# Another order of the copy, the exponential and the product with V, and new slots for the side steps

### What does this kernel compute?

```python
# L0: a stencil on each 256x256 sheet
f = relu(f + (-grad(A*f) + 0.5*grad2(B*f)) * dt)
# L1: adapter with an expert chosen per sequence
h = gelu(x @ down_W.T + down_b)
h = h @ expert_W[id].T + expert_b[id] + domain_emb[id]
x = layernorm(h @ up_W.T + up_b + x) * ln_gamma + ln_beta
# L2: two modulated layers, norms over the whole sheet
y = silu(scale * norm2d(x) + shift) @ W_in + b_in
x = silu(scale * norm2d(y) + shift) @ W_out + b_out + x
# L3: attention, 16 heads of 16, then a feed-forward of 1024
z = layernorm(x) * (1 + scale3) + shift3
q, k, v = z @ Wq + bq, z @ Wk + bk, z @ Wv + bv
s = q @ k.T / 4 + attention_bias          # 16 x 16 x 256 x 256
p = softmax(where(mask, -inf, s))
x = z + (p @ v) @ Wo + bo
x = x + gelu2(layernorm(x) * g2 + beta2) @ W1 ... @ W2 + b2
```

### Which lines change?

In each slot ScalarE issues the exponentials of head n first and then the copy of the turned probabilities of head n-2; before, it was the other way round. TensorE issues the product with V of the batch that ends at head n-3 before it turns the probabilities of head n-2; before, after. The three tables of slots get other numbers for many steps. No instruction is added or removed by the code.

```diff
--- before.py
+++ after.py
@@ -67,36 +67,36 @@
 
 LAG_T, LAG_V = 2, 3
 SLOTS = HEADS
-AT = {"x4": (30, 40), "ctx_spread": (17, 39), "ctx": (20, 36), "ctx_scale": (20, 36), "wo": (21, 37), "x5": (21, 38),
-      "inv5": (30, 40), "hn": (22, 39), "hn_turn": (24, 40), "hT": (23, 40), "x5b": (31, 51),
+AT = {"x4": (21, 43), "ctx_spread": (16, 41), "ctx": (20, 36), "ctx_scale": (20, 36), "wo": (21, 37), "x5": (21, 38),
+      "inv5": (21, 43), "hn": (22, 39), "hn_turn": (24, 40), "hT": (23, 40), "x5b": (38, 49),
       "w1": ((25, 26, 28, 29), (41, 42, 43, 45)), "h1": ((25, 26, 28, 29), (41, 42, 43, 45)),
-      "ff": ((26, 28, 29, 30), (42, 43, 45, 46)), "w2": ((31, 33, 33, 34), (47, 48, 49, 51)), "out": (35, 51),
-      "store": (51, 51), "prods_p": (1, 14), "prods": (1, 13), "diffs": (2, 15), "edges": (3, 15), "l0": (4, 17),
-      "x1": (5, 18), "relu": (5, 18), "x1_turn": (6, 20), "x1T": (6, 20), "res1": (7, 29), "down": (8, 21),
-      "hid": (8, 21), "expert": (9, 22), "expT": (8, 21), "up": (9, 23), "xs": (9, 23), "inv0": (11, 31),
-      "x2": (10, 24), "stat0": (10, 25), "avg0": (11, 26), "var0": (11, 27), "inv1": (13, 32), "x2_turn": (12, 28),
-      "aff0": (12, 28), "x2b": (13, 35), "y0": (12, 28), "w_in": (13, 29), "z": (14, 31), "avg1": (16, 32),
-      "var1": (16, 32), "inv2": (16, 38), "aff1": (17, 33), "y1": (17, 33), "w_out": (19, 35), "x3": (19, 36),
-      "inv3": (27, 39), "xn3": (20, 37), "x3_turn": (21, 37), "x4T": (22, 37), "q": (24, 39), "qf": (23, 39),
+      "ff": ((26, 27, 29, 30), (42, 43, 45, 46)), "w2": ((31, 33, 33, 34), (47, 48, 49, 51)), "out": (35, 51),
+      "store": (46, 52), "prods_p": (1, 14), "prods": (1, 13), "diffs": (2, 15), "edges": (3, 15), "l0": (4, 17),
+      "x1": (5, 18), "relu": (5, 18), "x1_turn": (6, 20), "x1T": (6, 19), "res1": (12, 17), "down": (8, 21),
+      "hid": (8, 21), "expert": (9, 22), "expT": (8, 21), "up": (9, 23), "xs": (9, 23), "inv0": (13, 25),
+      "x2": (10, 24), "stat0": (10, 25), "avg0": (11, 27), "var0": (11, 28), "inv1": (13, 30), "x2_turn": (12, 28),
+      "aff0": (12, 28), "x2b": (13, 27), "y0": (12, 28), "w_in": (13, 29), "z": (14, 31), "avg1": (16, 32),
+      "var1": (16, 32), "inv2": (15, 38), "aff1": (17, 33), "y1": (17, 33), "w_out": (19, 35), "x3": (19, 36),
+      "inv3": (18, 41), "xn3": (20, 37), "x3_turn": (23, 37), "x4T": (22, 37), "q": (24, 39), "qf": (23, 39),
       "q_split": (25, 40), "q_out": (25, 42), "k": (25, 40), "kf": (25, 40), "k_split": (26, 41), "k_out": (26, 41),
-      "v": (28, 45), "V": (29, 46), "mask": (20, 2)}
-AT_FIRST = {"s_trig": (1, 1), "s_onehot": (2, 2), "s_grid": (1, 1), "s_h1": (2, 2), "s_h2": (4, 4), "s_h2t": (5, 5),
-            "s_sel": (2, 2), "s_cond": (8, 8), "s_condt": (10, 10), "s_mask": (18, 18), "s_rows": (15, 15),
-            "x4": (32, 43), "s_fill": (1, 1), "s_bq": (16, 16), "s_w2": (34, 34), "prods_p": (0, 11),
-            "prods": (2, 4), "diffs": (2, 12), "edges": (2, 13), "l0": (2, 18), "x1": (3, 17), "relu": (3, 14),
-            "x1_turn": (3, 20), "x1T": (6, 15), "res1": (0, 21), "down": (4, 20), "hid": (6, 15), "expert": (5, 20),
-            "expT": (7, 15), "up": (6, 21), "xs": (5, 19), "inv0": (1, 24), "x2": (8, 20), "stat0": (8, 21),
-            "avg0": (13, 24), "var0": (9, 28), "inv1": (8, 28), "x2_turn": (14, 28), "aff0": (10, 29),
-            "x2b": (4, 25), "y0": (7, 31), "w_in": (15, 29), "z": (12, 31), "avg1": (15, 33), "var1": (13, 32),
-            "inv2": (11, 35), "aff1": (13, 33), "y1": (7, 33), "w_out": (18, 35), "x3": (17, 36), "inv3": (15, 39),
-            "xn3": (17, 37), "x3_turn": (20, 37), "x4T": (20, 37), "q": (21, 38), "qf": (20, 38),
-            "q_split": (26, 40), "q_out": (21, 42), "k": (23, 40), "kf": (20, 40), "k_split": (26, 41),
-            "k_out": (29, 42), "v": (28, 45), "V": (30, 45)}
-AT_LAST = {"ctx_spread": (19, 39), "ctx": (20, 42), "ctx_scale": (20, 35), "wo": (21, 42), "x5": (21, 40),
-           "inv5": (30, 48), "hn": (23, 42), "hn_turn": (24, 46), "hT": (23, 38), "x5b": (46, 55),
-           "w1": ((25, 27, 28, 29), (48, 50, 50, 57)), "h1": ((25, 26, 28, 29), (39, 49, 53, 54)),
-           "ff": ((26, 28, 29, 30), (43, 56, 56, 58)), "w2": ((31, 38, 42, 45), (59, 59, 61, 63)), "out": (62, 66),
-           "store": (77, 78)}
+      "v": (28, 45), "V": (29, 47), "mask": (20, 2)}
+AT_FIRST = {"s_trig": (1, 1), "s_onehot": (2, 2), "s_grid": (1, 1), "s_h1": (1, 1), "s_h2": (5, 5), "s_h2t": (6, 6),
+            "s_sel": (2, 2), "s_cond": (10, 10), "s_condt": (11, 11), "s_mask": (23, 23), "s_rows": (16, 16),
+            "x4": (30, 44), "s_fill": (0, 0), "s_bq": (17, 17), "s_w2": (24, 24), "prods_p": (0, 12),
+            "prods": (1, 11), "diffs": (1, 13), "edges": (3, 14), "l0": (2, 18), "x1": (3, 21), "relu": (5, 16),
+            "x1_turn": (4, 19), "x1T": (6, 16), "res1": (0, 18), "down": (4, 21), "hid": (6, 16), "expert": (5, 21),
+            "expT": (6, 16), "up": (7, 23), "xs": (6, 24), "inv0": (3, 23), "x2": (6, 24), "stat0": (6, 27),
+            "avg0": (10, 24), "var0": (10, 29), "inv1": (9, 27), "x2_turn": (13, 24), "aff0": (10, 29),
+            "x2b": (4, 28), "y0": (8, 25), "w_in": (14, 29), "z": (14, 29), "avg1": (17, 31), "var1": (18, 30),
+            "inv2": (13, 37), "aff1": (20, 33), "y1": (10, 33), "w_out": (18, 35), "x3": (22, 36), "inv3": (14, 37),
+            "xn3": (22, 37), "x3_turn": (22, 37), "x4T": (18, 37), "q": (23, 38), "qf": (19, 38),
+            "q_split": (25, 40), "q_out": (24, 41), "k": (23, 40), "kf": (24, 40), "k_split": (26, 41),
+            "k_out": (24, 41), "v": (24, 45), "V": (29, 45)}
+AT_LAST = {"ctx_spread": (15, 40), "ctx": (20, 36), "ctx_scale": (20, 38), "wo": (21, 36), "x5": (21, 39),
+           "inv5": (25, 43), "hn": (23, 40), "hn_turn": (24, 50), "hT": (23, 41), "x5b": (38, 70),
+           "w1": ((25, 26, 28, 29), (50, 52, 52, 55)), "h1": ((25, 26, 27, 29), (42, 47, 49, 49)),
+           "ff": ((26, 28, 28, 30), (43, 49, 58, 58)), "w2": ((31, 34, 44, 46), (60, 60, 61, 61)), "out": (79, 88),
+           "store": (78, 89)}
 SP_AT = {"front": (0, 7), "stacks": (1, 2, 9, 11), "mask": 6, "rows": (12, 3)}
 END = 2 * SLOTS
 STEPS = FB // 2
@@ -1032,7 +1032,6 @@
                     act.dma_start(x_out[j, :, 2 * b:2 * b + 2, :], x5b[:, 2 * b:2 * b + 2, :]).then_inc(stored[b], 16)
 
             def head(j, n, with_back):
-                copy_pt(lagged(j, n, LAG_T, with_back))
                 if n < HEADS:
                     g, h = n // GROUP, ORDER[n % GROUP]
                     if with_back or n >= PR:
@@ -1043,6 +1042,7 @@
                                                    ACT.Exp, bias=nmax[:, n, q:q + 1], scale=-1.0,
                                                    accum_out=rsum[:, g, q, h:h + 1])
                     ins.then_inc(prob_ok, 1)
+                copy_pt(lagged(j, n, LAG_T, with_back))
 
             def copy_pt(which):
                 if which is None:
@@ -1379,8 +1379,8 @@
                     pe.wait_ge(stack_loaded[n // GROUP], (j + 1) * 16 * 2 * len(STACK_RUNS))
                 if n < HEADS:
                     scores(j, n)
+                times_v(lagged(j, n, LAG_V, with_back))
                 turn_p(lagged(j, n, LAG_T, with_back))
-                times_v(lagged(j, n, LAG_V, with_back))
 
             for s in (pv_mm, pt_tr, wo_mm):
                 pe.sem_inc(s, LEAD)
```

### What does the profiler show before the change?

One profiled execution on the slowest core, in us unless ns is written; L12 is line 12 of the kernel. 1 busy time (PEld: TensorE's weight loads), 2 busy tenths in 40 slices (PEclk: granted clock), 3 DMA queues, 4 the chain that ended last, 5 costly groups with the idle time before them and its releaser, 6 DMA issues.

```text
span 975.5 us, 18086 instructions
## 1 busy us (share of the span) xinstructions
PE 874.9 (90%) x5643; PEld 666.6 (68%) x5731; DVE 766.6 (79%) x2375; ACT 733.7 (75%) x1901; POOL 239.2 (25%) x237
## 2 busy tenths in 40 slices
PE   7675878998999989998999989998999989999988
PEld 6354555776777767776777767776777767767766
DVE  7467687888888888888887888888888888867532
ACT  3133777978789787978789787978789787978772
POOL 1133122222242223222232223222232223121000
PEclk9577888999999999999999999999999999999999
DMA  9815453543537254543537254544537254554500
GB/s 257 230 45 126 129 157 115 153 134 113 158 114 200 82 144 138 148 129 118 153 120 195 82 150 132 148 129 121 150 122 193 82 151 131 139 139 144 167 9 22
DMA packets 133081, 130.88 MB, mean 134 GB/s; under 512 B 18265, under 2 KB 123481, under 8 KB 132969
## 3 DMA queue, kind: packets, MB, share of 16 engines
q1 hardware_dynamic: 101072, 111.49, 40.2%
q10 hardware_dynamic: 31914, 18.23, 6.5%
HBM read 112.61 MB, written 17.07 MB: 133 GB/s over the span
## 4 chain that ended last, share of the span: by engine, by line
PE 53%; ACT 18%; DVE 17%; issue 8%; DMA 2%; POOL 2%; SPq 0%; ACTq 0%; DVEq 0%; POOLq 0%
PE ff_ps L1319 11%; PE PT_ps L1345 6%; ACT Pr L1042 5%; PE G L1115 4%; PE ff_ps L1300 4%; PE ctx_ps L1366 4%; PE scores_ps L1331 4%; PE G L1200 3%; ACT L1042 3%; DVE bias L904 3%; PE G L1123 3%; ACT tanh L1024 3%; ACT ffT L1028 2%; PE ff_ps L1286 2%; PE scores_ps L1328 2%
## 5 line engine op out<-in xcount | busy, mean ns | idle before, releaser
L1042 ACT ACTIVATE Pr<-bias,nmax 128x256 f32<-128x256 f32 x512 | 255.6, 505 | 57.9 <-DVE nmax L904 57.4
L904 DVE CUSTOM_DVE_ANT_0 bias<-scores_ps,bias 128x256 f32<-128x256 f32 x512 | 196.2, 420 | 83.9 <-issue 40.2
L1054 ACT ACTIVATE PT<-PT_ps 128x512 f32<-128x512 f32 x256 | 152.0, 594 | 65.6 <-PE PT_ps L1345 37.4
L1345 PE MATMUL PT_ps<-ident,Pr 128*128 128x128 f32 x1024 | 156.4, 275 | 9.7 <-ACT Pr L1042 9.5
L544 POOL TENSOR_TENSOR rstd<-var,half_neg 128x2 f32<-128x2 f32 (+1 forms) x64 | 40.5, 632 | 401.0 <-DVE var L669 244.6
L1345 PEld LDWEIGHTS PT_ps<-ident,Pr 128*128 128x128 f32 x1024 | 120.9, 141 | 17.5 <-ACT Pr L1042 13.8
L1300 PE MATMUL ff_ps<-ctxT,w 128*128 128x256 f32 x480 | 116.4, 385 | 16.1 <-ACT ffT L1028 15.8
L1319 PE MATMUL ff_ps<-w,ffT 128*128 128x256 f32 x480 | 114.3, 384 | 2.8 <-DVE ffT L883 2.8
L1300 PEld LDWEIGHTS ff_ps<-ctxT,w 128*128 128x128 f32 x480 | 86.4, 190 | 34.1 <-ACT ffT L1028 21.3
L1331 PE MATMUL scores_ps<-k_stack,q_stack 96*128 96x256 bf16 x512 | 99.4, 275 | 10.4 <-issue 3.4
L1042 ACT ACTIVATION_READ_ACCUMULATOR Pr<-bias,nmax 128x1 f32 x512 | 100.1, 195 | 0.0
(11 more groups left out here) (219 smaller groups left out, 1685.2 us busy)
## 6 DMA issues: line engine op xcount, KB each, us to landing
bias<-in_fside_Bx16xSxS_dram SPq DMA_DIRECT2D x256, 256.0 KB, 3.1
part_dram<-front ACTq DMA_DIRECT2D x32, 384.0 KB, 2.8
q_stack<-part_dram SPq DMA_DIRECT2D x32, 192.0 KB, 3.4
k_stack<-part_dram SPq DMA_DIRECT2D x32, 192.0 KB, 4.0
F<-in_x_dram SPq DMA_DIRECT2D x16, 256.0 KB, 3.8
ada<-rows_dram SPq DMA_DIRECT2D x16, 256.0 KB, 5.0
q_stack<-part_dram SPq DMA_DIRECT2D x32, 128.0 KB, 3.4
k_stack<-part_dram SPq DMA_DIRECT2D x32, 128.0 KB, 3.8
```

Of the source, the lines that this page charges most:

```text
L904: nc.vector.tensor_tensor_reduce(out=t, in0=SP_[:, n % 2, q * S:(q + 1) * S], in1=t, scale=-1.0, scalar=BIG, op0=ALU.add, op1=ALU.min, acc ...
L1042: ins = nc.scalar.activation(Pr[:, n % PR, q, :], bias[:, n // CH % RING, 2 * (n % CH) + q, :], ACT.Exp, bias=nmax[:, n, q:q + 1], scale=-1.0,
L1054: nc.scalar.activation(PT[:, m % BATCH, :, :].rearrange("p c q -> p (c q)"), TP[:, m % 2, :], ACT.Identity).then_inc(pt_ok, 1)
L1345: ins = pe.transpose(TP[:, m % 2, c * S + q * P:c * S + (q + 1) * P], Pr[:, m % PR, q, c * P:(c + 1) * P], ident[:, :])
```

### What were the times without the change?

| | before |
|---|---|
| median of 3 runs | 976.27 us |
| profiled execution, its own time | 977.35 us |
| its span in the trace | 975.5 us |
| TensorE busy | 874.9 us, 90% |
| VectorE busy | 766.6 us, 79% |
| ScalarE busy | 733.7 us, 75% |
| GpSimd busy | 239.2 us, 25% |
| HBM traffic | 133 GB/s over the span |
| mean granted TensorE clock | 0.965 |

### What happened to the run time?

The edit cost 1.2% of the run time.

The changed kernel takes 987.52 us (median of 4 runs, 986.80 to 988.97) against 975.46 us (median of 4) of the kernel before: ratio 1.0119, with a 95% interval of 1.0105 to 1.0134. It is 1.2% slower.

What follows compares the result with a forecast made beforehand. The prediction took TensorE to bound the kernel through the long middle. From 976.3 us it took off 5 us for the middle and 0.4 us for the opening, about 971 us, range 957 to 986.

Steps and rivals of the forecast that it cites:

- TensorE bounds the middle: Long middle: TensorE busy 104.19 of 111 us per pair, 6.8 us open; VectorE and ScalarE have slack of 15 and 19.
- the exponential comes about 0.5 us earlier at the product with V: ScalarE, where the copy waited for the product with V: taken first, the exponential starts about 0.5 us earlier.
- the swap acts once in four heads: ScalarE in the middle: exponential before copy helps once in four heads, 8 x 0.49 = 3.9 us of delay per pair.
- a sixth of its 3.9 us: Share of ScalarE's saved delay let through as gain: 0.65 us per pair, 5 us over eight pairs.
- The way to a slower kernel: Product with V waits for late copies, 0.6 us in a third of 64 batches: 13 us, 989 us; slower: 0.30.
- the new slots of the middle are worth nothing: Middle's new slots: mostly another order on GpSimd, which idles, counted as zero.
- the opening gives back 0.43 us: Opening: second sequence's residual leaves the queue behind the mask; of VectorE's 3.48 us wait only 0.43 us come back.

### Why was the prediction wrong?

The main cause of the loss is ScalarE's order: the copy of the turned probabilities, taken behind the exponentials, delays side steps of ScalarE whose results TensorE waits for. A pair is two sequences, and its length is taken between two identical instructions five pairs apart. ScalarE's swap alone (the copy behind the exponentials) made a pair of the middle 110.49 us instead of 109.59 and the kernel 0.63% slower (interval 0.37 to 0.90%). With TensorE's swap on top the pair takes 110.95 us and the kernel is 1.16% slower (0.83 to 1.49%), while TensorE's swap alone (the product with V ahead of the turning) changed nothing (109.60 us, ratio 0.9987 with 0.9961 to 1.0013).

**That TensorE bounds the middle: right.** It was busy for 104.19 of 111 us in one stretch. Because of that, a delay of half a microsecond at a step which TensorE needs shows in the time wherever TensorE has no later wait to take it up.

**That the exponential comes about 0.5 us earlier at the product with V: right in size at the place that was looked at.** It came 0.49 us earlier, counted from the last GpSimd copy (L600) ahead of it. The step of ScalarE behind the exponentials and the copy gained nothing: it started 12.39 us behind the same GpSimd copy against 12.38 before.

**That the swap acts once in four heads, and that a sixth of its 3.9 us, 0.65 us per pair, reaches the end as a gain: wrong, and this is the step that failed.** The swap acts in every head, and the pair became 1.36 us longer. In its sum the prediction priced the instruction that moved forward and left out the one that moved back, and what stood behind it. Before, ScalarE copied while it had to wait for the maxima anyway. After, it waits for the maxima with nothing to do (its idle time ahead of exponentials rose from 7.3 to 15.5 us in 111 us, and its 8.4 us ahead of copies went to zero), and then the copy of 0.58 us stands between the exponentials and whatever comes next in its queue. The Trainium skill, PSUM — Partial Sum Buffer, section Engine vs sequencer instructions, says that ScalarE's queue is strict first in, first out; the trace agrees, as a tanh of the feed-forward started at 467.83 us, only when the copy started at 467.35 was nearly through, although its product had ended at 465.33 + 1.67 = 467.00. Where the next thing was a tanh or a Silu that TensorE needed, TensorE came late by 0.41 us at one place and 0.49 us at another in each pair, 0.90 in all. That these copies cause it is shown by putting three of four of them, all but the last of each batch of four heads, back ahead of the exponentials: the pair fell from 110.95 to 110.04 us. The time that was won at the exponential did not reach TensorE. The turning that uses an exponential comes two slots later, and the one turning per pair that had to wait for its input still does: with the new slots it waited 3.8 us over six pairs for exponentials in the old order, and 4.4 us for a copy in the changed kernel.

**The way to a slower kernel: right in its mechanism, wrong in its size, and only a third of the cause.** It said that the product with V would wait for a copy that stands behind a later head's exponentials, 0.6 us in a third of 64 cases, 13 us in all and 989 us. The waits are there: three per pair (0.55, 1.32 and 0.55 us), 14.5 us from 200 to 868 us. But of these most came back at the feed-forward products behind them, which waited 12.7 us before and 4.7 us after. Putting back the one copy that the product waits for, the last of each batch of four, took 0.47 us off the pair (110.95 to 110.48). The time of 989 us was close to the 987.5 us measured by luck: the mechanism is worth about 0.46 us per pair, not 1.6, and the rest is the side steps'.

**That the new slots of the middle are worth nothing: right.** With the new slots and the old order a pair takes 109.58 us against 109.59, and the kernel 977.75 us (ratio 1.0018, 0.9998 to 1.0038).

**That the opening gives back 0.43 us: not seen.** GpSimd's sum for the second sequence (L569) did leave its place behind the mask (L539), and VectorE then waited for the product alone (L1226). But the opening's other slots changed too. In the changed kernel that product started at 76.94 us instead of 70.88:

```profile
73.98 1.26 POOL L569 TENSOR_TENSOR front<-front,up_b 128x512 f32<-128x512 f32 x1
75.33 3.07 POOL L539 TENSOR_SCALAR mask_add<-mask_raw 128x512 bf16<-128x512 uint8 x2
...
76.94 1.92 PE L1226 MATMUL G<-upT,front 128*128 128x256 f32 x4
78.90 0.69 DVE L793 TENSOR_TENSOR front<-G,front 128x512 f32<-128x512 f32 x1 [2.81 <-PE G L1226]
```

The first of the GpSimd copies (L600), about 160 us in, came at 160.90 us with the new slots alone against 160.08 before, and at 161.34 in the changed kernel. With the old slots it came earlier, at 158.72 us with ScalarE's swap alone and at 158.37 with both swaps; the granted clock from 100 to 160 us was 0.89 and 0.86 there against 0.83 before. These are single traces. Which of the opening's slots costs this, and whether the swap or the clock made the opening shorter, was not tried.

The range (957 to 986 us) missed by 1.5 us. It leaned on a gain that no row priced: the sixth that was let through was a guess, and the rows beside it (idle time of an engine that has slack) could not have supported it.

### What carries over to other kernels?

When two instructions of an in-order engine change places, price three things: the one that comes earlier, the one that comes later, and everything that stands behind the pair in that queue. An instruction that can run while the engine has to wait anyway is free only in that place; moved behind the awaited one it can cost up to its length to whoever comes next. Here the 24 copies of a pair that are not the last of four, 0.58 us each, cost 0.90 us together, since only at two places of a pair did TensorE fall behind by them. And an operation shared by several heads waits for the latest of its inputs, so look at the last copy of the batch, and then at whether the consumer had slack behind it, as most of such a wait may be paid already.

### What did the runs show of the hardware?

The costs of the copies added up: with the last of four copies late the pair was 0.46 us longer, with the other three late 0.90, and with all late 1.36. Those of the two swaps did not: TensorE's alone cost nothing (109.60 against 109.59 us), ScalarE's alone 0.90, both 1.36. The mean of five pairs repeated to 0.02 us over the three kernels with the old order on ScalarE (109.58, 109.59 and 109.60), while whole runs of the kernel before spread from 969.04 to 980.05 us on one chip. The pair's length told kernels apart that the medians alone could not have ranked as finely.

A table load of ScalarE takes 1.28 us, and the next activation starts 1.30 us after the load's start (414.36 to 415.66). The Trainium skill, ScalarE: Activation LUTs, section What ACT_TABLE_LOAD costs, gives 1283 ns for the load, which the trace matches, and another 1380 ns of drain for a switch of the set. Here the activation ahead ended at about 414.34 us, so such a drain does not show at this switch, and the measurement decides.
